# Splitting the weighing of one head pair between VectorE and GpSimd in a four-layer graph attention kernel

**Profile.** One profiled execution on the slowest core, in us unless ns is written; L12 is line 12 of the kernel. 1 busy time (PEld: TensorE's weight loads), 2 busy tenths in 40 slices (PEclk: granted clock), 3 DMA queues, 4 the chain that ended last, 5 costly groups with the idle time before them and its releaser, 6 DMA issues. The chain is left out here.

```text
span 6404.8 us, 80592 instructions
## 1 busy us (share of the span) xinstructions
PE 5403.8 (84%) x26368; PEld 2814.3 (44%) x26368; DVE 3870.9 (60%) x5682; ACT 2533.7 (40%) x3028; POOL 2577.7 (40%) x1277
## 2 busy tenths in 40 slices
PE   6888888888888977888898988587778888888886
PEld 3444444535344443444444444476634444444442
DVE  6756465564656426666666675365566676667664
ACT  2434334252434423444444444354334433443443
POOL 2424233242424323555555455200124554455446
PEclk7999999998989987999999999788879989998998
DMA  3212122121212012322323222232222222322230
GB/s 98 57 40 70 37 58 57 40 61 49 64 36 70 27 37 64 87 68 64 87 65 91 57 77 60 80 112 85 87 69 80 59 70 64 89 59 69 64 83 28
DMA packets 269700, 419.67 MB, mean 66 GB/s; under 512 B 63235, under 2 KB 161923, under 8 KB 269315
## 3 DMA queue, kind: packets, MB, share of 16 engines
q1 hardware_dynamic: 269314, 414.47, 23.4%
HBM read 225.59 MB, written 35.13 MB: 41 GB/s over the span
## 5 line engine op out<-in xcount | busy, mean ns | idle before, releaser
L1257 POOL TENSOR_TENSOR L_probs<-L_probs,L_edge_t 128x1024 f32<-128x1024 f32 x768 | 1833.8, 2389 | 2459.7 <-ACT L_probs L839 2459.6
L1011 DVE TENSOR_REDUCE L_max_part<-L_small 128x1 f32<-128x512 f32 x2880 | 1859.4, 684 | 1351.1 <-PE L_small L564 1333.4
L564 PE MATMUL L_small<-L_k_stack,L_q_stack 96*128 96x512 f32 (+1 forms) x2880 | 1228.4, 492 | 244.5 <-DVE L_max_part L1011 210.3
L839 ACT ACTIVATE L_probs<-L_big 128x1024 f32<-128x1024 f32 x768 | 785.8, 1023 | 1151.4 <-PE L_big L595 1149.9
L1056 DVE TENSOR_TENSOR L_probs<-L_big,L_edge_t 128x1024 f32<-128x1024 f32 x768 | 937.5, 1221 | 357.7 <-ACT L_big L839 347.7
L595 PE MATMUL L_big<-L_q_stack,L_k_stack 98*128 98x512 f32 (+1 forms) x3072 | 1039.8, 456 | 125.0 <-DVE L_probs L1056 48.5
L564 PEld LDWEIGHTS L_small<-L_k_stack,L_q_stack 96*128 96x128 f32 (+1 forms) x2880 | 549.5, 202 | 1000.5 <-DVE L_max_part L1011 707.8
L609 PE MATMUL L_pv<-L_probs,L_v 128*32 128x512 f32 x6144 | 873.1, 642 | 0.3
L615 PE MATMUL L_rowsum<-L_probs,ones 128*32 128x512 f32 x6144 | 830.2, 613 | 0.0
L839 ACT ACTIVATE L_big<-L_big 128x1024 f32<-128x1024 f32 x768 | 785.7, 1023 | 18.0 <-PE L_big L595 17.3
L595 PEld LDWEIGHTS L_big<-L_q_stack,L_k_stack 98*128 98x128 f32 (+1 forms) x3072 | 586.2, 210 | 402.3 <-DVE L_probs L1056 119.0
(11 more groups left out here) (119 smaller groups left out, 4781.5 us busy)
## 6 DMA issues: line engine op xcount, KB each, us to landing
L_adj<-in_adj SPq DMA_DIRECT2D x384, 256.0 KB, 2.9
L_q_stack<-L_split_hi SPq DMA_DIRECT2D x384, 128.0 KB, 2.6
L_k_stack<-L_split_hi SPq DMA_DIRECT2D x384, 128.0 KB, 2.4
L_adj<-in_adj SPq DMA_DIRECT2D x64, 512.0 KB, 3.7
L_q_stack<-L_split_lo SPq DMA_DIRECT2D x192, 128.0 KB, 2.6
L_k_stack<-L_split_lo SPq DMA_DIRECT2D x192, 128.0 KB, 2.4
L_recip_bc<-recips_by_row SPq DMA_DIRECT2D x96, 256.0 KB
x_after_L<-L_y SPq DMA_DIRECT2D x40, 512.0 KB, 3.0
```

The source lines that it names most:

```text
L564: pe.matmul(tile[:, :], qs[g][0:k_max, h, c * P:(c + 1) * P], ks[g][0:k_max, h, mh * HALF:(mh + 1) * HALF], start=True, stop=True).then_in ...
L839: act.activation(out, tile[:, :], ACT.Exp).then_inc(exp_done, 1)
L1011: dve.tensor_reduce(max_part[:, h * NC + c, mh:mh + 1], tile[:, :], AX.X, ALU.max).then_inc(max_taken, 1)
L1257: pool.tensor_tensor(pr, pr, et[:, mc, None, nh * HALF:(nh + 1) * HALF].to_broadcast([P, 2, HALF]), ALU.mult).then_inc(probs_ready[0], 1)
```

**Old kernel.**

- time, median of 3 runs (lowest to highest): 6396.21 us (6394.86 to 6400.35)
- profiled execution: its own time, its span: 6406.59 us, 6404.8 us
- TensorE (PE) busy: 5403.8 us, 84%
- VectorE (DVE) busy: 3870.9 us, 60%
- ScalarE (ACT) busy: 2533.7 us, 40%
- GpSimd (POOL) busy: 2577.7 us, 40%
- mean granted TensorE clock: 0.902
- L1056, DVE weighs the second pair: 768 times, mean 1221 ns
- L1257, POOL weighs the first pair: 768 times, mean 2389 ns
- L839, ACT exp of 128x1024: 768 + 768 times, mean 1023 ns
- L809, ACT copy of 128x512: 384 times, mean 596 ns
- L1011, DVE row maximum of 128x512: 2880 times, mean 684 ns
- idle of PE before L564 and L527, waiting for a DVE maximum: 210.3 and 144.1 us

**Reference program.**

```python
def _L3_gnn_ref(x, adj, Wq, bq, Wk, bk, Wv, bv, Wo, bo, gamma, beta):
    q = (x @ Wq.T + bq).reshape(b, n, H, DK).transpose(0, 2, 1, 3)   # k, v alike
    logits = jnp.einsum('bhqd,bhkd->bhqk', q, k) / np.sqrt(DK)
    logits = logits + jnp.log(jnp.clip(adj, ADJ_MIN, None))[:, None, :, :]
    attn = jax.nn.softmax(logits, axis=-1)
    out = jnp.einsum('bhqk,bhkd->bhqd', attn, v)
    ...
    return _layer_norm(x + out, gamma, beta)
# L0: softmax(logits + 2*adj - 1) * (0.25 + 0.75*adj), renormalised, then a feed-forward part
# L1: scores + bias + log(adj + EPS), softmax, out + x
```

**Patch.** The second pair's exp becomes two instructions: first the last quarter of the queries of both heads, from PSUM to SBUF, then the first three quarters in place in PSUM. VectorE weighs the three quarters; GpSimd weighs the last quarter in SBUF, in place, after its own pair. TensorE and the copies of the edge factor wait for one semaphore more.

```diff
+DVE_COLS = 3 * HALF // 4
...
-                for ready in probs_ready:
+                for ready in (*probs_ready, rest_ready):
                     pe.wait_ge(ready, n + 1)
...
-                    out = probs[:, slot, 0, :, :].rearrange("p h n -> p (h n)") if t == 0 else tile[:, :]
-                    act.activation(out, tile[:, :], ACT.Exp).then_inc(exp_done, 1)
+                    if t == 0:
+                        act.activation(probs[:, slot, 0, :, :].rearrange("p h n -> p (h n)"), tile[:, :], ACT.Exp
+                                       ).then_inc(exp_done, 1)
+                    else:
+                        heads = tile[:, :].rearrange("p (h n) -> p h n", n=HALF)
+                        rest, own = heads[:, :, DVE_COLS:HALF], heads[:, :, 0:DVE_COLS]
+                        act.activation(probs[:, slot, 1, :, DVE_COLS:HALF], rest, ACT.Exp).then_inc(rest_exp_done, 1)
+                        act.activation(own, own, ACT.Exp).then_inc(exp_done, 1)
...
-                dve.tensor_tensor(probs[:, p_slot(s), 1, :, :], big_slot()[:, :].rearrange("p (h n) -> p h n", n=HALF),
-                                  et[:, mc, None, nh * HALF:(nh + 1) * HALF].to_broadcast([P, 2, HALF]), ALU.mult
+                heads = big_slot()[:, :].rearrange("p (h n) -> p h n", n=HALF)
+                dve.tensor_tensor(probs[:, p_slot(s), 1, :, 0:DVE_COLS], heads[:, :, 0:DVE_COLS],
+                                  et[:, mc, None, nh * HALF:nh * HALF + DVE_COLS].to_broadcast([P, 2, DVE_COLS]), ALU.mult
                                   ).then_inc(probs_ready[1], 1)
...
                 pool.tensor_tensor(pr, pr, et[:, mc, None, nh * HALF:(nh + 1) * HALF].to_broadcast([P, 2, HALF]),
                                    ALU.mult).then_inc(probs_ready[0], 1)
+                pool.wait_ge(rest_exp_done, n + 1)
+                pr = probs[:, p_slot(s), 1, :, DVE_COLS:HALF]
+                pool.tensor_tensor(pr, pr, et[:, mc, None, nh * HALF + DVE_COLS:(nh + 1) * HALF].to_broadcast(
+                    [P, 2, HALF - DVE_COLS]), ALU.mult).then_inc(rest_ready, 1)
```

More of the change, by code:

```diff
@@ L178, in attention_layer @@
         probs_ready = [sem(f"probs_ready{t}") for t in range(2)]
+        rest_exp_done, rest_ready = sem("rest_exp_done"), sem("rest_ready")
         sums_out, sums_in, recip_ready, recip_out, recip_in = (
```

**Effect.** The kernel needs nearly the same time, 0.17% more.

| | before | changed |
|---|---|---|
| time, median of 20 runs (lowest to highest) | 6398.61 us (6391.48 to 6405.35) | 6408.95 us (6400.18 to 6420.88) |
| ratio, 95% interval | | 1.0017 [1.0010, 1.0024] |
| profiled execution: its own time, its span | 6406.59 us, 6404.8 us | 6402.92 us, 6401.1 us |
| DVE busy | 3870.9 us | 3725.9 us |
| ACT busy | 2533.7 us | 2581.7 us |

The kernel became 0.17% slower, about 10 us. The two profiled executions don't show that: the one of before lies above all its timed runs, the one of after near its lowest. So the spans aren't compared, only where time went in them.

A forecast was written before the change was run, and what follows sets the result against it. A loop through VectorE, TensorE and ScalarE, not TensorE's own work, was taken to set the pace in steps with maxima and turning. 54 + 22 - 16 = 60 us faster gave 6336 us, between 6280 and 6380.

The forecast's parts named there:

- GpSimd's cost: Weighing the moved quarter: some 0.65 us a step more, with room in 5 us steps; about 16 us lost at ends of passes.
- The loop of a step that turns adjacency: Steps with maxima and turning: a 5.12 us loop through VectorE, TensorE and ScalarE gains about 0.18 us; 300 times, 54 us.
- The other steps with maxima: The other 270 steps with maxima but no turning, TensorE nearer its limit: 0.08 us gained in each, 22 us.
- The split exp: One activation more on ScalarE: a start costs about 0.1 us, so the second exp ends 0.05 to 0.15 us later.
- The 53 waits of 18.5 us: Ends of passes: TensorE already waits for GpSimd 53 times, 18.5 us in all; up to 0.65 us more each.
- The steps of L0 without maxima: Steps in L0 that carry no maxima: claimed to give nothing.
- The strongest way to a slower kernel: GpSimd holds TensorE at those 53 places and as many new ones, 69 us; gain only 30; about 6435 us; slower: 0.08.

**Why the prediction was wrong.**

The kernel was forecast 60 us faster (6336 us, 6280 to 6380) and became 10 us slower, 6398.61 to 6408.95 us. The main cause: the last quarter that was moved to GpSimd costs 40 us of the whole kernel, the split exp 15 us more, and together they eat all of the 45 us that a shorter weighing on VectorE is worth. The kernel before, 6399.76 us beside these runs, took 6354.66 us with only VectorE's weighing shortened; with the split exp too, but the quarter left unweighed, 6369.34 us; with GpSimd weighing the quarter, 6408.95 us. In the forecast's terms: the gain of the shorter weighing, split exp taken off, was put at 54 + 22 = 76 us and is 30 (6399.76 to 6369.34); GpSimd's cost was put at 16 and is 40. What part of these shares came with the granted clock (0.902 before, 0.906 in the two kernels without the quarter, 0.905 in the changed one, each in its profiled run) no run separates.

- **The loop of a step that turns adjacency** (weighing, maximum, turning, copy, exps, weighing; 5.12 us, 300 times 0.18 us): wrong, and with it the 54 us. The forecast took the maximum that begins right as the weighing ends for one that waits for the weighing. Its other input, the scores that TensorE makes behind the row sums, came at the same moment. In the kernel before TensorE began them at 5716.44 us (first line below). In the changed kernel such a maximum starts 0.54 us behind that beginning, which gives 5716.98 us here, when the weighing ended at 5716.99. The two ended together, and only one was shortened. What sets the pace is TensorE's order: from these scores to those of the next step (last line below) it is 5721.56 - 5716.44 = 5.12 us, in which the profile shows the matmuls idle only the 0.55 us for the maximum made from these scores, and the weighing isn't on that path.

```profile
5716.44 0.73 PE L564 MATMUL L_small<-L_k_stack,L_q_stack 96*128 96x512 f32 x2
...
5721.56 0.73 PE L564 MATMUL L_small<-L_k_stack,L_q_stack 96*128 96x512 f32 x2
```

- **What shows this:** the step stayed at 5.12 us and VectorE idled 0.20 us for TensorE. All steps with maxima and a turning (but the last of a pass) took 1796 us together before and 1801 after. With those scores moved ahead of the row sums they take 1791 us with the long weighing and 1752 with the short one, and the whole kernel 6403.67 and 6365.89 us: then the weighing is on the path, and shortening it pays.
- **The other steps with maxima** (0.08 us each, 22 us): wrong in place. The ordinary ones stayed at 4.16 us. What gained were the first steps of a pass and those with other work for VectorE.
- **The split exp** (0.05 to 0.15 us a step): right in size. Two exps lasted 5720.84 - 5718.91 = 1.93 us from the first start to the last end, three last 5714.34 - 5712.34 = 2.00. In the whole kernel it costs 15 us, by the difference of two runs.
- **GpSimd** (0.65 us a step, with room for it; 16 us at the ends of passes): undersized. The quarter takes 0.73 us undisturbed and 0.78 on average, and it costs 40 us. The 53 waits of 18.5 us that the forecast scaled up were read as TensorE's, but they are idle time of its weight loads; its matmuls did not idle for GpSimd there at all before, and do now for 14.0 us, in 20 places. The forecast said that the steps of L0 without maxima give nothing. They lose: plain ones last about 3 us, and GpSimd's two weighings of a step 2.39 + 0.73 us, so GpSimd falls behind, and VectorE's normalisation comes late; that step takes 78.3 us over the 8 graphs instead of 66.6. With the split undone in these passes alone the kernel took 6392.03 us, 17 us less. Where the other 23 us arise wasn't isolated by a run and stays open; the traces can't place them, for L3 alone differs by 12 us between two traces in which its code is the same.
- **The strongest way to a slower kernel** (a gain of 30 us, and GpSimd holding TensorE for 69 us at 106 places; 0.08 for slower, 6435 us) is what happened in kind: the gain is 30 us and GpSimd's cost 40. But the holds that were to make it up are 14.0 us in 20 places; most of the 40 us isn't in them.

**What to carry to other kernels.**

An instruction that starts as another ends doesn't show that it waited for it: look when each of its other inputs came, and where two come together, shortening one gives nothing until the other is moved. A step that repeats hundreds of times can stay the same to 0.01 us while the time goes to the rare steps, so a helper engine's room is to be read where the steps are shortest, not from the mean. And work moved from one engine to another can come back in part as longer instructions of the first: VectorE's weighing became 205 us shorter, but its busy time fell by 145 us, and by 180 with the quarter left unweighed. Last, idle time of TensorE's weight loads isn't idle time of its matmuls; the two are to be read apart.

**What the runs showed of the hardware.**

VectorE and GpSimd hold each other up in SBUF. A normalising instruction of 128x256 on VectorE takes 0.40 us at its shortest. Of the 64 on L0's rows 21 ran beside an instruction of GpSimd in the kernel before, and 20 of these took longer, up to 2.46 us; the 43 others all took 0.40 to 0.41. In the changed kernel, where GpSimd has fewer gaps, 50 ran beside one and 49 took longer; the median rose from 0.40 to 0.81 us, and with GpSimd's quarter left out it is 0.40 again. In the other direction the quarter of 0.73 us took 1.71 us beside a subtraction of two SBUF tensors on VectorE. The weighing on VectorE, with one input in PSUM and one in SBUF, kept to 0.92 to 0.96 us in all 768 cases.

The Trainium skill, page "SBUF — State Buffer", section "Who interferes with whom", says that the two engines share a pair of ports, that GpSimd and a VectorE instruction in a two-port mode block each other fully there, whoever issues first holding the pair for its whole instruction, and that a VectorE instruction with at most one SBUF input, outside its two-port modes, is not touched by that. The trace agrees on both: 0.40 us against up to 2.45, and 0.92 to 0.96 us for the weighing. Whether the normalising instruction runs in a two-port mode no run here shows.

A quarter of the columns is not a quarter of the time on GpSimd: 1024 columns took 2.38 us and 256 took 0.73, which makes about 2.15 ns a column and 0.18 us for each instruction (an estimate from these two).
